# The first query weight block is loaded behind the value weights, ahead of the own-tile copies

### Which function is being tuned?

```python
x = x + _layernorm(attn(_layernorm(x), wq, wk, wv, wo))     # x: 4 x 2048 x 2048, f32
x = x + _layernorm(ffn(_layernorm(x), gate, up, down))
# attn: causal, 32 query heads and 8 key/value heads of 64, rotary embedding on q and k
q = rope((x @ wq)...); k = rope((x @ wk)...); v = x @ wv
out = softmax(mask(q k^T / 8)) v @ wo
# ffn: weights are int32 values 0..255, minus 128, times a scale for each row; inner size 8192
h = silu(x Wg^T) * (x Wu^T);  return h Wd^T
```

### What does the change do?

`wq_load(0)` is issued right behind the four loads of value weights, ahead of the first `own` copy, in place of behind the copy of tile 10. Nothing else changes: the same bytes, destination and semaphore. Its destination, `c.wq[0]`, is used by nothing else before.

```diff
+    wq_load(0)
     for t in range(NK, NX):
         own(t)
-        if t == 10:
-            wq_load(0)
     def wo_part(k):
```

### What did one profiled run look like?

One profiled execution on the slowest core, in us unless ns is written; L12 is line 12 of the kernel. 1 busy time (PEld: TensorE's weight loads), 2 busy tenths in 40 slices (PEclk: granted clock), 3 DMA queues, 4 the chain that ended last, 5 costly groups with the idle time before them and its releaser, 6 DMA issues.

```text
span 1922.4 us, 28521 instructions; the slowest of 8 cores (1901.0 to 1922.4 us)
## 1 busy us (share of the span) xinstructions
PE 1829.8 (95%) x9444; PEld 897.0 (47%) x9444; DVE 1016.2 (53%) x1726; ACT 933.0 (49%) x1165; POOL 515.0 (27%) x737
## 2 busy tenths in 40 slices
PE   4959899999989999999999999999999999999997
PEld 2425666666534444444444444444444444444443
DVE  5865778887746785555555555555553131031316
ACT  3533588888882236666666666666661000000004
POOL 0001233333340004444444444444442000000000
PEclk9989999999999999999999999999999999999999
DMA  9895323334176645555554444444448644444466
GB/s 203 201 141 77 56 45 67 67 71 73 24 160 186 182 110 102 110 108 109 109 109 87 87 87 87 87 88 88 88 87 193 149 76 77 77 76 77 77 145 259
DMA packets 114623, 206.75 MB, mean 108 GB/s; under 512 B 77585, under 2 KB 77969, under 8 KB 105905
## 3 DMA queue, kind: packets, MB, share of 16 engines
q0 software_dynamic: 30880, 121.71, 36.8%
q1 hardware_dynamic: 83602, 83.22, 16.3%
HBM read 285.13 MB, written 23.07 MB: 160 GB/s over the span
## 4 chain that ended last, share of the span: by engine, by line
PE 85%; DMA 6%; ACT 3%; DVE 3%; issue 2%; SPq 0%; POOL 0%; ACTq 0%; DVEq 0%; POOLq 0%
PE ps L838 39%; PE ps L846 20%; PE ps L756 6%; PE ps L716 6%; PE ps L736 5%; PE ps L673 4%; PE ps L625 2%; ACT slab L996 2%; DMA slab<-dsc 2%; DMA slab<-slab 2%; PE ps L612 2%; DMA slab<-wk_p 1%; DMA slab<-xb 1%; PE ps L783 0%; PE ps L791 0%
## 5 line engine op out<-in xcount | busy, mean ns | idle before, releaser
L838 PE MATMUL ps<-slab 128*128 128x512 bf16 x3472 | 749.9, 379 | 1.6 <-ACT slab L1051 1.6
L838 PEld LDWEIGHTS ps<-slab 128*128 128x128 bf16 x3472 | 339.5, 98 | 411.8 <-issue 2.6
L846 PE MATMUL ps<-slab 128*128 128x512 bf16 x2048 | 444.2, 380 | 3.8 <-DVE slab L1300 3.8
L846 PEld LDWEIGHTS ps<-slab 128*128 128x128 bf16 x2048 | 200.6, 98 | 247.2 <-issue 7.0
L1051 ACT COPY slab<-ps 128x512 f32<-128x512 f32 x310 | 181.3, 585 | 258.0 <-PE ps L838 257.1
L996 ACT ACTIVATE slab<-ps 128x1024 bf16<-128x1024 f32 (+1 forms) x288 | 274.5, 976 | 41.7 <-PE ps L716 37.9
L910 ACT ACTIVATE lnt<-mv,epsv 128x1 f32<-128x1 f32 x40 | 11.9, 298 | 506.4 <-DVE negm L1474 427.5
L1043 ACT ACTIVATE slab<-slab,qt 128x2048 bf16<-128x2048 bf16 x124 | 241.4, 1996 | 12.8 <-DMA slab<-wg_p 7.7
L513 POOL TENSOR_TENSOR slab<-slab,mask_s 128x128 bf16<-128x128 bf16 (+1 forms) x320 | 120.9, 388 | 266.7 <-ACT slab L996 265.3
L1300 DVE TENSOR_SCALAR slab<-slab 128x2048 bf16<-128x2048 bf16 x68 | 45.2, 690 | 272.2 <-DMA slab<-wd_p 235.3
L1364 DVE TENSOR_TENSOR slab<-ps,slab 128x512 f32<-128x512 f32 x62 | 42.9, 692 | 267.1 <-PE ps L838 257.7
(11 more groups left out here) (113 smaller groups left out, 1593.7 us busy)
## 6 DMA issues: line engine op xcount, KB each, us to landing
slab<-wg_p POOLq DMA_DIRECT2D x64, 512.0 KB, 6.9
slab<-wu_p POOLq DMA_DIRECT2D x64, 512.0 KB, 7.0
slab<-wd_p POOLq DMA_DIRECT2D x64, 512.0 KB, 5.2
slab<-xb SPq DMA_DIRECT2D x16, 1024.0 KB, 7.1
slab<-wq_p POOLq DMA_DIRECT2D x8, 1024.0 KB, 8.1
slab<-xown SPq DMA_DIRECT2D x8, 1024.0 KB, 7.3
x2scr<-slab SPq DMA_DIRECT2D x8, 1024.0 KB, 4.8
slab<-x2scr SPq DMA_DIRECT2D x8, 1024.0 KB, 14.8
```

The source lines that it names most:

```text
L838: ins = e.matmul(bank(c, chain_bank(n, name)), weight(n, wn)[:, k * 128:(k + 1) * 128], tokens(tn, k), start=(k == 0 and m not in AFTER), ...
L846: return e.matmul(bank(c, DBANK[tt]), hdown(c, ib)[:, tt * 128:(tt + 1) * 128], c.wd[(hq * 16 + i) % DS][:, ic * 512:(ic + 1) * 512], star ...
```

### How long did it take before?

| what | value |
|---|---|
| median of 3 executions | 1924.56 us (1921.92 to 1928.62) |
| the profiled execution, slowest core (core 1) | 1922.4 us span |
| spans of all cores in it | 1901.0 (core 0) to 1922.4 us; core 3 1921.4 us |
| TensorE matmul busy | 1829.8 us, 95% |
| mean DMA, 30 to 60 us of core 1 | 245 GB/s, the 16 engines busy all the time |
| mean DMA, 125 to 146 us of core 1 | 94 GB/s, engines busy by the profile all the time |
| loads of query blocks, core 1, issue to landing | 8.0 us shortest, 8.1 median, 32.4 longest |

### What happened to the run time?

New time over old: 0.9947, so faster.

With the change the kernel takes 1915.01 us (median; 1913.44 to 1915.78 in three of four executions) against 1923.43 us before (1921.92 to 1928.62). The ratio is 0.9947, 95% interval 0.9928 to 0.9965, so the gain is small but clear of noise. The 8.4 us are half of the 17 to 19 us that were forecast.

What follows compares the result with a forecast made beforehand. TensorE was taken to set the pace in projection tiles 5 to 15. Core 3's 1903.6 - 1.3 (cold restart) + 2.2 (profile to median) + 2.5 (early cost) is about 1907, less 1 for scatter: 1906 us, range 1898 to 1917.

Steps and rivals of the forecast that it cites:

- The main cause: Projection stage, near 125 us: moving the query block's load removes TensorE's wait, 21.0 us on core 1, which reaches the end.
- The step on what collides: Late DMA transposes: the load issued at 116.3 us and the transpose of 121.5 us, 28.5 us long, hold each other up.
- The early cost: Load at about 37 us, sharing DMA engines with value weights and x tiles 5 to 7: 2 to 3 us charged.
- spans less waits: Whole span, each core's wait taken off in full: core 3 1903.6, core 1 1901.4, core 0 1894.6 us.
- the small terms for the median and the scatter: Whole span: 2.2 us added between profile and median; core to core scatter may take 1 us off.

### Why was the prediction right in direction and twice too large in size?

**The main cause stands.** The prediction said that TensorE's long idle stretch near 125 us, the hole, is made by the query block's load, reaches the end of the program, and goes when the load is moved. Before the change the stretch was 6.4 to 21.0 us on the eight cores (mean 13.6); with the change no core waits more than 0.8 us there. With the load moved a little later instead, behind the last x tile, attention began at 185.8 us in the mean of one profiled execution, against 201.8 before: so the hole with its cold restart (matmuls at the lower clock) was worth 16.0 us on the mean core, and that kernel took 1909.9 us, against 1927.5 for the kernel before in the same session. This is what made the kernel faster.

**The step on what collides was wrong.** It said that the load and the DMA transposes hold each other up. The load issued two tiles later lies among four transposes and lands in 8.6 to 11.2 us, and the transpose beside it in 5.4 to 8.8 us, and TensorE does not wait. The slow case had an x tile in flight too when the load was issued. On core 1 before the change the load was issued at 116.3 us, 3.0 us behind an x tile and 2.4 us behind a transpose, and another x tile and transpose followed at 121 us. All but the first x tile were slow, as the timeline and the DMA view of 116 to 150 us of the kernel before show (issue, count, KB, median us to landing):

```profile
113.36 0.33 SPq L386 DMA_DIRECT2D slab<-xb  x1
113.89 5.67 SPq L374 DMA_TRANSPOSE slab<-slab  x1
...
slab<-wq_p POOLq DMA_DIRECT2D x1, 1024.0 KB, 32.4
slab<-xb SPq DMA_DIRECT2D x1, 1024.0 KB, 29.2
slab<-slab SPq DMA_TRANSPOSE x2, 31.3
```

TensorE's 21.0 us ended at 145.5 us with the transpose of 113.9 us, which landed at 145.3, and not with the one issued at 121.5 us that the prediction read, which landed at 152.6. With the load four tiles earlier, between x tiles, the hole moved to the stretch from 89 to 115 us and was 9.7 to 23.5 us. With one x tile loaded once more just ahead of the harmless late load, waits of 4.0 to 23.7 us came back on cores 4 to 7. They were long where a transpose behind that tile had been issued before the load, and short where it came with it (13.4 us and more, against 4.0). One core alone, the other seven idle, had the hole with 13.9 us, so it is made by one core's own transfers. The error cost the forecast nothing, since the load is through before the first transpose in its new place, but it hid that a place without any cost was two tiles away.

**The early cost was mis-sized: 2.5 us charged, 6.0 measured.** The prediction reasoned that a megabyte more takes 4 us at 245 GB/s and that tile 5's matmul has 8 us to spare. The path is another one. With the load ahead of it, x tile 5 landed in 12.0 to 12.8 us, where it takes 5.2 to 7.8 us with the load left out. VectorE works in program order: it waits 3.4 to 5.1 us for that tile, and behind that stands a key rotation that has to free a bank for the second value matmul, at 65 us, long before tile 5's own matmul at 83.5 us. TensorE's wait there grew from 2.9 us to 6.3 to 8.0 us, and on core 1 the 16 matmuls behind it took 6.4 us instead of 3.6 (5.1 to 6.5 us over the cores), at a granted clock of 0.55 in the stretch of 65 to 72 us, so mostly at the lower of its two levels, 1.2 GHz. With the load left out the wait was 2.9 us, the matmuls took 3.6 us, and attention began at 185.8 us against 191.9.

**A term was missing: 2.7 us in the mean, 4.5 us at the top, given back behind the projections.** The prediction carried spans less waits straight to the end. It took as support that cores 3 and 0 differ in span "by about as much" as in this wait; the spans differ by 20.4 us and the waits by 11.4, and 7.0 us of the rest lie behind the first scores (1716.3 and 1709.3 us). The part from the first scores to the end was 1712.1 us in the mean before and 1714.8 after; its longest was 1716.3 and 1720.8 us. On one core alone it was 1705.5 and 1704.8 us. So eight cores cost each other 7 us there before the change and 10 after. Part of it can be seen where weight blocks arrive. Near 740 us four cores waited 1.9 to 2.7 us at a time with the change, and their gate and up products took 753 to 756 us instead of 751; before, one core did. Near 1490 us the eight cores waited 3.0 to 4.7 us with the change and 1.3 to 4.1 us before, and one core alone did not wait.

Before, the holes had spread the cores over 19.4 us at the start of attention; now they start within 3.2 us and ask for their weights together. Five kernels with eight cores, one profiled execution each, agree with that: spread starts (19.4 us, 16.6 us with the load four tiles earlier) had 1712.1 and 1713.5 us, starts close together (3.2, 2.7 and 5.9 us) had 1714.8, 1715.2 and 1715.4 us. It is no proof that the spread is the cause, as no kernel changed the spread and nothing else, and 2.7 us is small for single executions. That other cores cost 7 to 10 us in this part is shown by the runs on one core; why it was 10 and not 7 stays open.

The Trainium skill, HBM Reference, section Specifications (TRN2), says that the two cores of a pair share one memory domain's bandwidth, and that a change bound by DMA should be measured with the pair active. The runs on one core agree that it matters: alone, the change gained 18.9 us in one profiled execution each, and among eight cores 8.4; the early wait was 1.2 us alone and 6.3 to 8.0 among eight. They leave seven cores idle, so they do not show how much of it is the other core of the pair.

**The sum.** On the mean core 16.0 us of hole went, 6.0 came back early and 2.7 later, which leaves the 7.2 us by which the spans shortened (1913.9 to 1906.6). This is a split of the measured difference and no check of it: the kernels with the load left out and with the load later both reach attention at 185.8 us. For the slowest core, the forecast went by core 3: attention from 205.1 - 17.8 - 1.3 + 2.5 = 188.5 us, and 1716.3 us behind it. Measured was core 4, with 193.4 and 1720.8 us. So 4.9 us were missed ahead of attention, 3.5 of them the early cost, and 4.5 us behind it; the small terms for the median and the scatter came to 0.4 us less than assumed, which makes 1915.0 out of 1906. The time stayed within the range of 1898 to 1917 us by 2 us, and since no term of the forecast stood for the 4.5 us, that is in part luck.

### What carries over to other kernels?

Before moving a load, list everything that is in flight with it, where it is and where it goes: here a cast weight load beside transposes alone cost nothing, among other loads 6 us, and beside x tiles and transposes 16 us. Price the new place not by the consumer of the delayed tile but by everything that stands behind it on an in-order engine. And carry a gain to the end by the mean over the cores rather than by the slowest one's own wait: which core is slowest changed here, and the part behind was 2.7 us longer in the mean.

### What did the runs show of the hardware?

- Three streams at once are not three shares. In the stretch of 125 to 146 us of core 1 before the change the DMA engines count as fully busy and move 94 GB/s (core 1, 30 to 60 us: 245 GB/s with loads alone); a load that lands in 8.1 us elsewhere took 32.4, and transposes, 8.1 us in the median of this core, took 31. With an x tile added ahead of a late load, the tile landed in 6.7 us on one core and the load and the transpose went on being slow for 27 us more. The Trainium skill, DMA: Bandwidth & Descriptors, section Queues, rings and completion order, says that each engine takes turns between its queues packet by packet. No run here shows the order of the packets. Why the mixture is so much slower stays open, as does why the size goes from 6 to 21 us between cores that run the same program; the order in which the load and the transpose were issued goes with it in one run.
- The same added megabyte lengthened a wait of 2.9 us to 6.3 to 8.0 us on eight cores, and on one core alone the wait was 1.2 us, while the collision of load, x tile and transposes was as large on one core (13.9 us) as on eight (mean 13.6). Two losses that look alike in the chain of waits have different owners: what the cores share, and the core's own transfers.
- A wait of 2.9 us of TensorE left the following matmuls warm on one core (3.61 us for 16, granted clock 1.00) and a wait of 6.75 us left them cold (6.42 us, 0.55).
